# Two graph layers on 8 cores: row tile 0 aggregated in one fp32 pass, with the order of loads and engine work changed around it

**Trace summary.** How to read it: one execution, slowest core, us unless ns; L and a number is a source line. 1 busy time by engine, 2 the same in 40 slices (tenths; PEclk the granted TensorE clock), 3 DMA queues, 4 the chain that set the end, 5 groups by cost and what they waited for, 6 DMA issues and landing times.

```text
span 81.1 us, 1546 instructions; the slowest of 8 cores (80.1 to 81.1 us)
## 1 busy us (share of the span) xinstructions
PE 71.4 (88%) x560; PEld 55.6 (69%) x560; DVE 52.6 (65%) x153; ACT 29.1 (36%) x70; POOL 33.5 (41%) x57
## 2 busy tenths in 40 slices
PE   4999999148999999979999999999999999999600
PEld 3677787105778877548686868866868888889500
DVE  0031245997487997789979682815322999697870
ACT  6136756690010922648471514232512111111110
POOL 5000006799999999999987902020000000000000
PEclk9999999965569999999999999999999999999985
DMA  1897999998898000000000000000000000080202
GB/s 20 282 188 222 344 372 370 284 109 217 333 408 325 24 0 0 0 12 4 0 0 0 4 0 8 0 0 0 0 0 0 0 8 0 0 259 34 95 34 96
DMA packets 3031, 8.22 MB, mean 101 GB/s; under 512 B 336, under 2 KB 592, under 8 KB 3024
## 3 DMA queue, kind: packets, MB, share of 16 engines
q1 hardware_dynamic: 3024, 8.13, 32.5%
HBM read 7.08 MB, written 1.05 MB: 100 GB/s over the span
## 4 chain that ended last, share of the span: by engine, by line
PE 59%; POOL 19%; issue 12%; DVE 5%; ACT 1%; POOLq 0%; DVEq 0%
POOL adj_h L189 6%; PE agg_ps L293 5%; PE agg_ps L294 5%; PE agg_ps L295 5%; POOL y_h L185 5%; PE agg_ps L339 4%; PE agg_ps L276 4%; PE agg_ps L271 4%; PE uz_ps L329 4%; PE uz_ps L334 4%; PE uz_ps L330 4%; PE uz_ps L225 4%; PE agg_ps L265 3%; POOL up L193 3%; POOL x_up L196 3%
## 5 line engine op out<-in xcount | busy, mean ns | idle before, releaser
L434 ACT ACTIVATE std<-moments,eps 128x1 f32<-128x1 f32 x16 | 4.7, 295 | 29.4 <-DVE moments L533 29.4
L265 PE MATMUL agg_ps<-y_h,adj_h 128*128 128x257 f16 x64 | 9.9, 295 | 3.2 <-POOL adj_h L189 1.8
L511 DVE SCALAR_TENSOR_TENSOR adj_l<-adj_in,scale,adj_h 128x1024 f16<-128x1024 f32 x8 | 10.6, 1326 | 3.0 <-POOL adj_h L189 3.0
L294 PE MATMUL agg_ps<-z_l,adj_h 128*128 128x256 f16 x40 | 10.9, 273 | 0.0
L293 PE MATMUL agg_ps<-z_h,adj_h 128*128 128x256 f16 x40 | 10.9, 273 | 0.0
L295 PE MATMUL agg_ps<-z_h,adj_l 128*128 128x256 f16 x40 | 10.9, 273 | 0.0
L196 POOL TENSOR_SCALAR x_up<-x_in,up 128x256 f32<-128x256 f32 x8 | 9.8, 1228 | 1.3 <-POOL up L193 1.3
L189 POOL TENSOR_SCALAR adj_h<-adj_in,scale 128x1024 f16<-128x1024 f32 x8 | 9.0, 1119 | 1.3 <-DVE scale L497 1.3
L276 PE MATMUL agg_ps<-y_h,adj_l 128*128 128x257 f16 x64 | 9.3, 292 | 0.0
L415 ACT ACTIVATE adj_l<-adj_in 128x1024 bf16<-128x1024 f32 x8 | 8.4, 1049 | 2.4 <-DMA adj_in<-adjt 2.3
L265 PEld LDWEIGHTS agg_ps<-y_h,adj_h 128*128 128x128 f16 x64 | 5.8, 103 | 5.0 <-POOL y_h L185 2.2
(11 more groups left out here) (105 smaller groups left out, 142.7 us busy)
## 6 DMA issues: line engine op xcount, KB each, us to landing
adj_in<-adjt SPq DMA_DIRECT2D x8, 512.0 KB, 12.8
xt_in<-xt SPq DMA_DIRECT2D x4, 256.0 KB, 5.2
x_in<-x SPq DMA_DIRECT2D x2, 256.0 KB, 11.0
w_in<-w SPq DMA_DIRECT2D x1, 512.0 KB, 10.5
x_in<-x SPq DMA_DIRECT2D x1, 512.0 KB, 16.5
out<-res SPq DMA_DIRECT2D x1, 512.0 KB, 3.2
k_in<-k SPq DMA_DIRECT2D x1, 256.0 KB, 3.4
out<-res SPq DMA_DIRECT2D x1, 256.0 KB, 2.5
```

The lines of the kernel that those rows point to most:

```text
L265: nc.tensor.matmul(agg_ps[i % 3][:, 0:F + 1], adj_block(adj_h, i, k), y_h[:, k, 0:F + 1], start=(k == 0), stop=False)
L294: nc.tensor.matmul(bank[:, 0:F], adj_block(adj_h, i, k), z_l[:, k], start=False, stop=False)
L511: nc.vector.scalar_tensor_tensor(adj_l[:, i], adj_in[:, i], col(scale, OF_ADJ[i]), adj_h[:, i], ALU.mult, ALU.subtract).then_inc(adjl_read ...
```

**Starting point.**

- median of 3 executions: 84.29 us (83.52 to 85.05)
- the profiled execution: own time: 82.89 us
- the profiled execution: span from first to last instruction, slowest core: 81.1 us (80.1 to 81.1 on the 8 cores)
- TensorE busy: 71.4 us (88%)
- VectorE, ScalarE, GpSimd busy: 52.6, 29.1, 33.5 us
- share of the chain that ended last: PE, POOL, issue, DVE: 59%, 19%, 12%, 5%
- bytes moved: 8.22 MB

**Reference program.**

```python
def _L0_gnn_ref(x, a, kernel):
    t = jnp.einsum('bnm,bmf->bnf', a, x)
    out = jax.nn.relu(jnp.einsum('bnf,fd->bnd', t, kernel))
    mask = (jnp.sum((x != 0).astype(jnp.float32), axis=-1, keepdims=True) > 0).astype(jnp.float32)
    return out * mask

def _L1_gnn_ref(x, adj, W):
    deg = jnp.sum(adj, axis=-1, keepdims=True)
    agg = jnp.einsum('bij,bjf->bif', adj, x) / jnp.maximum(deg, 1e-6)
    out = jnp.einsum('bnf,of->bno', jnp.concatenate([x, agg], axis=2), W)
    return jax.nn.relu(out)

# x (8,1024,256), adj (8,1024,1024), kernel (256,256), W (256,512), all fp32
x = _layernorm(x + _L0_gnn_ref(x, adj, L0_gnn_kernel), axis=-1)
x = _layernorm(x + _L1_gnn_ref(x, adj, L1_gnn_W), axis=-1)
```

**Modification.**

- Tile 0 of layer 0 takes neither a scale nor a split: 8 fp32 matmuls of adj_in and y (with its own ones column) make it. Its ReLU goes to ScalarE, its x comes from a TensorE transposition of xt_in. adj_h and adj_l of tile 0 are made at the end of layer 0, for layer 1.
- y_h (4 instructions) and x_up (7 of them, tiles 1 to 7) go from GpSimd to ScalarE. x_up of tile 1 reads a transposed tile of xt_in.
- x is loaded in one transfer of 1 MB behind adjacency tile 4, instead of in three parts between the tiles.
- W gets a magnitude and scale step of its own, 16 warm-up matmuls become 20, y_l reads y from PSUM, and the orders on the engines differ.

```diff
@@ -27,14 +27,11 @@
     X1_UP = 2.0 ** 11
     Z_DOWN = 2.0 ** -19
     MASKED = 2.0 ** 40
-    WARM_UPS = 16
+    WARM_UPS = 20
     assert T == 8 and PER == 2 and FT == 2
 
 
-    OF_ADJ, OF_W, COLUMNS = [0, 1, 2, 4, 5, 6, 7, 8], 3, 9
-
-    BATCHES = [(0, 1), (1, 1), (2, 1), (3, 2), (5, 1), (6, 1), (7, 1), (8, 1)]
-    WA3 = 3
...
-            load_adj(0)
-            load_adj(1)
-            load_x(0)
-            load_adj(2)
+            for i in range(4):
+                load_adj(i)
             sp.dma_start(w_in[:], w1).then_inc(w_loaded, 16)
-            load_adj(3)
-            load_x(1)
             load_adj(4)
-            load_adj(5)
-            load_x(2)
-            load_adj(6)
-            load_adj(7)
+            sp.dma_start(x_in[:], x).then_inc(x_loaded, 16)
+            for i in range(5, T):
+                load_adj(i)
 
             for first, end in STORES:
...
-            def y_high(p):
-                pool.wait_ge(ys_ready, 1)
-                pool.wait_ge(yf_ready[p], 1)
-                nc.gpsimd.tensor_scalar(y_h[:, pair(p), 0:F], y[:, pair(p)], y_s[:], 1.0, ALU.mult, ALU.mult).then_inc(yh_ready, 1)
+            nc.gpsimd.memset(y[:, :, F:F + 2], 1.0).then_inc(consts, 1)
+            nc.gpsimd.memset(col(eps0, 0), LN_EPS / X1_UP ** 2).then_inc(eps0_ready, 1)
 
             def adj_high(i):
                 pool.wait_ge(scale_ready[i], 1)
-                nc.gpsimd.tensor_scalar(adj_h[:, i], adj_in[:, i], col(scale, OF_ADJ[i]), 1.0, ALU.mult, ALU.mult).then_inc(adjh_ready, 1)
-
-            def x_scaled(i):
-
-                nc.gpsimd.tensor_scalar(col(up, i), col(scale, OF_ADJ[i]), y_s[:], 1.0, ALU.mult, ALU.mult).then_inc(up_ready, 1)
-                pool.wait_ge(x_loaded[X_PART_OF[i]], 16)
-                pool.wait_ge(up_ready, i + 1)
-                nc.gpsimd.tensor_scalar(x_up[:, i], x_in[:, i], col(up, i), 1.0, ALU.mult, ALU.mult).then_inc(xup_ready, 1)
+                nc.gpsimd.tensor_scalar(adj_h[:, i], adj_in[:, i], col(scale, i), 1.0, ALU.mult, ALU.mult).then_inc(adjh_ready, 1)
+
+            def units(i):
+
+                nc.gpsimd.tensor_scalar(col(up, i), col(scale, i), y_s[:], 1.0, ALU.mult, ALU.mult).then_inc(up_ready, 1)
+                pool.wait_ge(up_ready, i)
                 nc.gpsimd.tensor_scalar(col(eps0, i), col(up, i), col(up, i), LN_EPS / X1_UP ** 2, ALU.mult, ALU.mult).then_inc(eps0_ready, 1)
 
             def norm0(i):
@@ -201,18 +184,23 @@
                 pool.wait_ge(less_ready, i + 1)
                 nc.gpsimd.tensor_scalar(x1[:, i], pre0[:, i], col(less_mean, i), rstd[:, 0, i:i + 1], ALU.add, ALU.mult).then_inc(x1_ready, 1)
 
-            y_high(0)
-            y_high(1)
+            pool.wait_ge(ys_ready, 1)
+            adj_high(1)
+            units(1)
+            adj_high(2)
+            units(2)
+            adj_high(3)
+            norm0(0)
+            units(3)
+            norm0(1)
+            adj_high(4)
+            units(4)
+            norm0(2)
+            for i in range(5, T):
+                adj_high(i)
+                units(i)
+                norm0(i - 2)
             adj_high(0)
-            y_high(2)
-            y_high(3)
-            x_scaled(0)
-            adj_high(1)
-            x_scaled(1)
-            for i in range(2, T):
-                adj_high(i)
-                x_scaled(i)
-                norm0(i - 2)
             norm0(T - 2)
             norm0(T - 1)
 
...
+            def sum_magnitudes(c, ready, before=None):
+                pe.wait_ge(ready, 1)
+                if before is not None:
...
+            def aggregate_plain(first, end):
+
                 if first == 0:
-                    pe.wait_ge(adjh_ready, i + 1)
-                    if i == 2:
-                        pe.wait_ge(masked_ready, 1)
-                    if i >= 3:
-                        pe.wait_ge(pre0_ready, i - 2)
-                        pe.wait_ge(deg_kept_ready, i - 2)
+                    pe.wait_ge(adj_loaded[0], 16)
                 for k in range(first, end):
-                    if i == 0 and k % PER == 0:
+                    if k % PER == 0:
+                        pe.wait_ge(yf_ready[k // PER], 1)
+                    last = nc.tensor.matmul(agg_ps[0][:, 0:F + 1], adj_block(adj_in, 0, k), y[:, k, 0:F + 1], start=(k == 0), stop=(k == T - 1))
+                if end == T:
+                    last.then_inc(agg0_done, 1)
+
...
+                    pe.wait_ge(masked_ready, 1)
+                if i == 3:
+                    pe.wait_ge(rel0_ready, 1)
+                    pe.wait_ge(deg_kept_ready, 1)
+                if i > 3:
+                    pe.wait_ge(pre0_ready, i - 3)
+                    pe.wait_ge(deg_kept_ready, i - 2)
+                for k in range(T):
+                    if i == 1 and k % PER == 0:
                         pe.wait_ge(yh_ready, k // PER + 1)
                     nc.tensor.matmul(agg_ps[i % 3][:, 0:F + 1], adj_block(adj_h, i, k), y_h[:, k, 0:F + 1], start=(k == 0), stop=False)
 
...
                     if i == 0:
-                        pe.wait_ge(scale_ready[T - 1], 1)
+                        pe.wait_ge(adjl_ready, T)
+                        pe.wait_ge(scale_ready[0], 1)
                     elif i < LATE:
-                        pe.wait_ge(pre0_ready, i + 5)
+                        pe.wait_ge(pre0_ready, i + 4)
...
+            def transpose_x(i):
+
+                pe.wait_ge(yl_ready, 3 + i)
+                for k in range(FT):
+                    last = nc.tensor.transpose(tr_ps[i][:, k * P:(k + 1) * P], xt_in[:, i // PER, k, i % PER * P:(i % PER + 1) * P], ident[:])
+                last.then_inc(xtr_done, 1)
+
             def transpose_x1(i):
                 pe.wait_ge(x1_ready, i + 1)
                 if i >= 2:
                     pe.wait_ge(x1tl_ready, i - 1)
+                elif i == 0:
+                    pe.wait_ge(pre0_first, 1)
                 else:
-                    pe.wait_ge(yf_ready[2 + i], 1)
+                    pe.wait_ge(xup_ready, 1)
                 for k in range(FT):
                     last = nc.tensor.transpose(tr_ps[i % 2][:, k * P:(k + 1) * P], x1[:, i, k * P:(k + 1) * P], ident[:])
                 last.then_inc(tr_done, 1)
 
...
-            sum_magnitudes(1)
-            high_y_high(0, PER, T)
-            high_y_low(0)
-            low_y_high(0)
-            sum_magnitudes(2)
+
+            aggregate_plain(0, 4)
+            sum_magnitudes(1, mag_ready[1])
+            aggregate_plain(4, T)
+            sum_magnitudes(2, mag_ready[2], before=1)
             high_y_high(1)
             high_y_low(1)
             low_y_high(1)
-            sum_magnitudes(WA3)
+            sum_magnitudes(3, mag_ready[3], before=2)
+            transpose_x(0)
+            transpose_x(1)
             high_y_high(2)
             high_y_low(2)
+            low_y_high(2)
+            sum_magnitudes(OF_W, w_mag_ready, before=3)
+            high_y_high(3)
             transpose_x1(0)
-            low_y_high(2)
-            for i in range(3, T):
-                if i + 1 < T:
-                    sum_magnitudes(i + 1)
+            high_y_low(3)
+            sum_magnitudes(4, mag_ready[4], before=OF_W)
+            low_y_high(3)
+            transpose_x1(1)
+            project_uz_high(0)
+            high_y_high(4)
+            sum_magnitudes(5, mag_ready[5], before=4)
+            project_uz_low(0)
+            project_uz(1)
+            high_y_low(4)
+            transpose_x1(2)
+            low_y_high(4)
+            for i in range(5, T):
+
+                c = (i + 1) % T
+                sum_magnitudes(c, mag_ready[c], before=i)
                 high_y_high(i)
                 project_uz(i - 3)
                 high_y_low(i)
@@ -412,7 +441,7 @@
...
+                nc.scalar.activation(y[:, pair(p), 0:F], y_pair(p), ACT.Copy).then_inc(yf_ready[p], 1)
+
+            def y_high(p):
+                if p == 0:
+                    act.wait_ge(ys_ready, 1)
+                act.wait_ge(yf_ready[p], 1)
+                nc.scalar.activation(y_h[:, pair(p), 0:F], y[:, pair(p), 0:F], ACT.Copy, scale=y_s[:]).then_inc(yh_ready, 1)
+
+            def relu_first():
+                act.wait_ge(kept0_ready, 1)
+                act.wait_ge(agg0_done, 1)
+                nc.scalar.activation(rel0[:], agg_ps[0][:, 0:F], ACT.Relu, scale=kept0[:]).then_inc(rel0_ready, 1)
+
+            def x_scaled(i):
+
+                act.wait_ge(up_ready, i)
+                if i == 1:
+                    act.wait_ge(xtr_done, 2)
+                else:
+                    act.wait_ge(x_loaded, 16)
+                source = tr_ps[1][:, 0:F] if i == 1 else x_in[:, i]
+                nc.scalar.activation(x_up[:, i], source, ACT.Copy, scale=col(up, i)).then_inc(xup_ready, 1)
 
...
+            abs_adj(3)
             abs_w()
-            abs_adj(3)
+            x_scaled(1)
+            abs_adj(4)
             root(0, 0)
+            root(0, 1)
+            x_scaled(2)
+            x1t_high(0)
```

(167 more changed lines are left out.)

20 lines of the change are left out of this document (9 added, 11 removed).

**Outcome.** Faster: a run takes 6.5% less time than it did.

| | before | after |
|---|---|---|
| median | 83.91 us (83.40 to 85.05, 4 runs) | 78.31 us (78.15 to 78.54, 4 runs) |
| ratio, 95% interval | | 0.9355 (0.928 to 0.9429) |
| profiled execution: own time, span of the slowest core | 82.89, 81.1 us | 78.42, 75.8 us |
| spans of the 8 cores | 80.1 to 81.1 us | 74.9 to 75.8 us |
| TensorE's mean granted clock by core | 0.942 to 0.974 | 0.983 to 1.000 |

The account below looks back on a forecast made before the run. The prediction took the supply of split tiles, above all GpSimd's serial work, to bound the first half. It summed 84.3 - 4.1 (tile 4 earlier) + 0.3 (warm-ups) to about 80.4 us, between 78.8 and 82.5.

Parts of the forecast that it names:

- the gain is the time at which layer 0 reaches its dense rhythm: From about 35 us TensorE has no gaps until the last aggregation; the change shortens only what comes before.
- The stall that it feared there: First aggregation of layer 1, stalled by VectorE's low parts and tile 0's late splits; with TensorE's gaps and half clock, near 84.8 us.
- tile 0 in fp32 would run from 14.0 to 17.9 us: Layer 0's first tile: eight fp32 multiplications take about 3.9 us, ending some 4.7 us earlier than the 22.64 before.
- tile 4 would end near 34.3 us: Layer 0: tile 2 near 24, tile 3 near 28, tile 4 near 34.3 instead of 38.41 us, a gain of 4.1 us.
- y_h would be cheaper on ScalarE: Start of layer 0: about 0.6 us per piece on ScalarE; on GpSimd 1.36 us for two overlapped, 2.76 for two slowed.
- GpSimd's serial work bounds the start: First half: supply of split tiles sets the pace, above all GpSimd's chain from 12.63 us through y_h, adj_h and x_up.
- four more warm-ups cost 0.3 us: Before the first projections: extra warm-ups push them by perhaps 0.3 us, and the scale of y hangs on them.

**Why the prediction was right in direction and too cautious.**

**The main cause.** The change takes 5.6 us off (83.91 to 78.31 us, ratio 0.9355), because TensorE works without a gap and at full clock from 14.3 us on. Before, it stood idle for 3.9 us between 14 and 35 us (busy 1.37 of 4.00, 3.90 of 4.50 and 6.86 of 7.50 us in the three stretches with gaps), 3.3 of them for adj_h and y_h from GpSimd, and ran at a granted clock of 0.50 from 18 to 22.5 us. As an estimate the low clock took 2.4 us more: the last two passes of tile 0 and the first of tile 1 took 5.04 us (19.01 to 24.05), where three passes take 2.67 at full clock (18.07 to 20.74 in the kernel after). Tile 4 of layer 0 ends at 32.81 us instead of 38.39, and the rest of the kernel takes as long as before (43.0 us, 42.7 before). None of the parts that were tried alone brings this. They are limits one behind the other. With one part undone in the changed kernel: the old load order costs 4.7 us (83.01 us), 16 warm-ups instead of 20 cost 1.9 us (80.23), GpSimd's old work 1.9 us (80.25; there GpSimd waited 3.46 us for the late x, so it is the two together that cost). Done alone in the kernel before, moving y_h and x_up gave 1.8% (ratio 0.9817), and a full clock by filler matmuls nothing that can be measured (0.9947, interval up to 1.0004).

**That the gain is the time at which layer 0 reaches its dense rhythm: right.** The prediction said that nothing would shorten the part behind it, and the 43.0 against 42.7 us show it. The stall that it feared there, from the splits of tile 0 moved to the end of layer 0, did not come: TensorE waited for nothing.

**That tile 0 in fp32 would run from 14.0 to 17.9 us: right.** It ran from 14.33 to 18.18, 3.9 us long, and needed neither the scale nor a split. Tile 1 followed with no wait, and ended at 20.90 (forecast 21), tile 2 at 24.09 (24).

**That tile 4 would end near 34.3 us: too late by 1.5 us.** This is the step that failed, the term of the sum that was mis-sized: 4.1 us were forecast, 5.6 measured. Tile 2 ended as forecast, tile 3 then 0.9 us early (27.07 us instead of 28), and tile 4 with the two projections by W took 5.7 us, not 6.3. The forecast named no wait that would fill these 1.5 us, and there was none: TensorE waited for nothing from 14.3 us on. It gave 10.3 us to the stretch from the end of tile 2 to the end of tile 4, and 8.7 were measured. Even in the kernel before, with the same two projections and 0.6 us of waits in it, that stretch took 9.5 us (28.91 to 38.39). Which instruction was priced too high stays open. The rest of the miss is small: 0.3 us for the warm-ups, and 0.4 us because the kernel before took 83.91 us and not 84.3 (and 84.3 - 4.1 + 0.3 is 80.5, not 80.4).

**That y_h would be cheaper on ScalarE: right.** It took 0.65 us each there (1.95 us for three; 0.6 forecast). The 2.76 us for two on GpSimd were no price of GpSimd alone. With y_h back on GpSimd in the changed kernel, where VectorE reads y from PSUM, GpSimd took 0.67 us for each of the first three, though a y_l of VectorE fell within them; in the kernel before the last two took 1.38 us each while VectorE made adj_l and y_l from two SBUF operands. The Trainium skill says in "SBUF — State Buffer" (Who interferes with whom) that a VectorE instruction with two SBUF inputs contends with a GpSimd instruction that reads SBUF. These durations agree: on every core of the two profiles the last two y_h took 2.75 us together before, and three took 2.02 us with y from PSUM. A y_l was quicker as well, 0.74 us against a median of 1.14 before, but TensorE waited for no y_l on the slowest core of either kernel.

**That GpSimd's serial work bounds the start, and the rest follows: only the first of several limits.** With GpSimd relieved and 20 warm-ups but tile 0 still split, the kernel took 82.47 us: TensorE idled 1.6 us or more before tile 0. On six of the eight cores the clock then fell, and on two it stayed at 1.2 GHz until about 24 us (24 instructions in 4 us, 41 on a core that kept 2.4 GHz). With fillers in those gaps as well, it took 81.10 us. In the changed kernel the fp32 tile stands where the gaps were, and it needs nothing that GpSimd makes. The Trainium skill says in "TensorE: Matmul & The Clock Gate" (What's actually happening): "the default state is throttled, and activity releases the throttle." The runs agree as far as the clock fell only behind idle time and stayed at 0.986 or more with the fillers; two cores idled as long and kept 2.4 GHz.

**That four more warm-ups cost 0.3 us: wrong in sign.** With 16 in the changed kernel the median was 80.23 us instead of 78.31 (the intervals of the ratios, 0.9345 to 0.9719 and 0.928 to 0.9429, overlap; the executions, 79.40 us and more against 78.54 and less, do not). On two cores the first inputs landed about 0.6 to 0.7 us after the last warm-up, and the first projection then took 3.75 us instead of 1.97. If the warm-ups cost anything on cores whose inputs land in time, it is too little to be seen: the shortest span of a core was 74.5 us with 16 and 74.6 with 20. With eight cores the kernel's time is that of the unluckiest. The same accident may have been in some executions of the kernel before, which scattered over 83.40 to 85.05 us where the change scatters over 78.15 to 78.54; this is not shown. In its profile the slowest core took 3.11 us for the first projection, without a wait ahead of it. With 20 warm-ups and nothing else the kernel before took 83.34 us beside 85.01, but the quickest executions of both took 83.2 us, so the effect there stays open.

**The load order, on which the forecast put no weight, is a condition of the rest.** With x's parts between the adjacency tiles as before, the changed kernel took 83.01 us (81.99 to 83.65). ScalarE waited 1.9 us for each of three adjacency tiles on the slowest core, TensorE stood idle for 3.7 us there and fell to a granted clock of 0.77 from 30 to 36 us, and the cores where they came in time spanned 75.4 and 75.6 us, as in the change. In the kernel before this was hidden: on its slowest core ScalarE took adjacency tile 2 at 14.0 us, and GpSimd came to its adj_h only at 23.3 us. Faster engines made the loads the limit, and the load order took that limit away.

**What stays open.** The fp32 tile was never tried by itself: the load order was not tried on the kernel before alone, nor tile 0 split with the late x. So how the remaining 2.8 us between 81.10 us (GpSimd relieved, 20 warm-ups, fillers) and 78.31 us divide between the fp32 tile, the loads and the new engine orders is not settled. With the fp32 tile 0, 20 warm-ups and the new orders, but the early x and GpSimd's old work, the kernel also took 83.01 us: without the late x the fp32 tile and the new orders are worth little (ratio 0.9881).

**What to carry to other kernels.**

When one engine sets the pace, look what stands right behind it (an idle engine's clock, the landing of the loads on each core), because a part that gains nothing alone can be what makes the others pay. If TensorE waits for prepared operands at the start, give it a tile that needs no preparation, even at a dearer precision: here 3.9 us of fp32 work covered the preparation of tile 1, and with the later work and loads arranged to suit TensorE never waited again. On several cores, read the landing of the first loads on every core, and put a load that is needed late behind all that is needed early.

**What the runs showed of the hardware that was not expected.**

- Of 11 cores that waited 0.5 to 1.0 us for the first projection's input behind the warm-ups, five ran it in 3.75 us and six in 1.97 us, with 1.00 in the column of the granted clock also where it took 3.75; what tells the two cases apart is not known.
- GpSimd's y_h took 1.38 us each beside VectorE instructions with two SBUF operands (adj_l and y_l in the kernel before), and 0.67 us beside a y_l that read y from PSUM.
- With the same program and data sizes, adjacency tiles landed up to 1.9 us later on one core than ScalarE could take them and in time on another; the spans of the cores ranged over 5.6 us (75.4 to 81.0).
- In one execution, after the same idle gap of 1.6 us ahead of tile 0, the granted clock was 0.62 and 0.53 in the 4 us from 16 and from 20 us on one core, and 1.00 in both on another; six of the eight cores fell.
